# A graph network's merge stages: TensorE's table values loaded into fixed registers after a group's products instead of ahead of them

**Profiler page.** One profiled execution on the slowest core, in us unless ns is written; L12 is line 12 of the kernel. 1 busy time (PEld: TensorE's weight loads), 2 busy tenths in 40 slices (PEclk: granted clock), 3 DMA queues, 4 the chain that ended last, 5 costly groups with the idle time before them and its releaser, 6 DMA issues. The chain is left out here.

```text
span 6056.1 us, 109515 instructions
## 1 busy us (share of the span) xinstructions
PE 4411.4 (73%) x20702; PEld 3139.7 (52%) x20703; DVE 3463.6 (57%) x11447; ACT 2393.6 (40%) x5908; POOL 3488.0 (58%) x3294
## 2 busy tenths in 40 slices
PE   1998467666677754566659999997555669888887
PEld 1888344444444443555546777775444535444444
DVE  4998155555555546666652333333666558777776
ACT  1999134444444434434333333332111124333343
POOL 2776684444567873433555222453646667777776
PEclk9999677777767656778779999998666679999898
DMA  4998444444444534544444444442655434444445
GB/s 84 323 329 289 101 97 113 111 104 100 110 112 116 117 77 119 143 123 132 126 124 137 123 127 123 133 125 77 143 112 130 103 79 129 119 118 117 115 110 104
DMA packets 949427, 783.23 MB, mean 129 GB/s; under 512 B 86768, under 2 KB 805645, under 8 KB 948974
## 3 DMA queue, kind: packets, MB, share of 16 engines
q1 hardware_dynamic: 795038, 568.31, 31.9%
q0 software_dynamic: 139104, 197.12, 15.0%
q10 hardware_dynamic: 14832, 13.51, 1.2%
HBM read 430.30 MB, written 359.82 MB: 130 GB/s over the span
## 5 line engine op out<-in xcount | busy, mean ns | idle before, releaser
L875 PE MATMUL relate_pm<-relate_mk,const_Wrel 128*128 128x512 f32 x1616 | 768.5, 632 | 33.9 <-DVE relate_mk L781 33.9
L1395 POOL DMA_INDIRECT norm_ring<-t_h,const_gidx x391 | 392.1, 1003 | 630.7 <-PE norm_sums L1448 461.2
L1517 POOL DMA_INDIRECT attend_ring<-t_node,const_gidx x392 | 399.4, 1019 | 510.6 <-PE attend_sums L1636 367.5
L1533 POOL DMA_INDIRECT attend_ring<-t_nodeq,const_qidx x392 | 623.9, 1592 | 119.5 <-issue 117.9
L1395 POOL DMA_INDIRECT weigh_ring<-t_h,const_gidx x391 | 379.2, 970 | 481.4 <-PE weigh_sums L1448 271.5
L738 POOL DMA_INDIRECT relate_got<-t_state,relate_gi x416 | 489.3, 1176 | 152.8 <-issue 124.6
L1395 POOL DMA_INDIRECT close_ring<-t_mix,const_gidx x391 | 392.4, 1003 | 304.8 <-PE close_sums L1448 118.1
L781 DVE SCALAR_TENSOR_TENSOR relate_mk<-relate_marks,relate_ehT 128x512 f32<-128x512 uint8 x808 | 501.9, 689 | 81.2 <-ACT relate_ehT L838 68.1
L875 PEld LDWEIGHTS relate_pm<-relate_mk,const_Wrel 128*128 128x128 f32 x1616 | 321.0, 204 | 413.0 <-issue 307.0
L1636 PE MATMUL attend_sums<-attend_ring,attend_pick 128*128 x1568 | 514.8, 491 | 0.1
L750 POOL DMA_INDIRECT t_sums<-relate_row,relate_si x392 | 436.9, 1115 | 126.5 <-issue 118.6
(11 more groups left out here) (294 smaller groups left out, 10127.4 us busy)
## 6 DMA issues: line engine op xcount, KB each, us to landing
t_node<-enter_hp SPq DMA_DIRECT2D x97, 512.0 KB
t_state<-close_xo SPq DMA_DIRECT2D x97, 260.0 KB
relate_x<-t_state SPq DMA_DIRECT2D x97, 260.0 KB
t_sums<-const_zeros SPq DMA_DIRECT2D x97, 258.0 KB
relate_ag<-t_sums SPq DMA_DIRECT2D x97, 258.0 KB
enter_x<-in_x_dram SPq DMA_DIRECT2D x97, 256.0 KB
t_xb<-enter_xb SPq DMA_DIRECT2D x97, 256.0 KB, 3.3
t_nodeq<-enter_hq SPq DMA_DIRECT2D x97, 256.0 KB
```

The lines of the kernel that those rows point to most:

```text
L875: te.matmul(self.pm[g.half % len(self.pm)][:, :], self.c["Wrel"][:, r, :], self.mk[:, r % self.MK], start=r == 0, stop=r == self.R - 1).th ...
L1395: pl.indirect_dma_start(out=self.ring[:, (t % RING) * D:(t % RING + 1) * D], out_offset=None, in_=self.table[:, :], in_offset=bass.Indirec ...
L1517: pl.indirect_dma_start(out=self.ring[:, (t % RING) * 2 * D:(t % RING + 1) * 2 * D], out_offset=None, in_=self.table[:, :], in_offset=bass ...
L1533: pl.indirect_dma_start(out=self.ring[:, (t % RING) * 2 * D + D:(t % RING + 1) * 2 * D], out_offset=None, in_=self.side_table[:, :], in_of ...
```

**Old kernel.**

| what | us |
|---|---|
| median of three runs (6066.56 to 6072.24) | 6071.48 |
| profiled execution: its time / its span | 6057.82 / 6056.1 |
| attend, 650 to 2330: TensorE busy, granted clock | 1102.46, 0.69 |
| weigh, 2330 to 3150: TensorE busy, granted clock | 487.37, 0.79 |
| norm, 3150 to 4180: TensorE busy, granted clock | 984.51, 0.98 |
| close, 4180 to 4850: TensorE busy, granted clock | 383.04, 0.67 |
| relate, 4850 to 6056: TensorE busy, granted clock | 1001.89, 0.91 |

**Task.**

```python
h = relu(layernorm(x))
# layer 0 (attend): edge weight from both ends, then a sum over incoming edges
aggr = segment_sum(sigmoid(relu(ef @ We1 + be1) @ We2 + be2)[:, 0][:, None] * h[row], col, n)
# layer 1 (weigh): mean of x[src] * edge_weight;  layer 2: two mean-aggregations (norm, close)
agg = segment_sum(x[src] * edge_weight[:, None], dst, n) / maximum(deg, 1)[:, None]
# layer 3 (relate): 8 relation matrices, segment_sum; another path, not touched
```

**Change tried.** The table becomes one row of 32 values (128 bytes) per group: node tile, ring place, bank place, eight each, and the count of rows (or, in attend, quads of tiles) to wait for. A row for the group past the last, of zeros, is added. TensorE holds a group's values in registers allocated once per stage; `next_route` loads the next group's behind the products, and the first group's are loaded at the start of the stage. Each use copies the register first (`snap`). The count of groups that a block needs (`pace`) is also read after the block's loop, for the block that follows, on TensorE and VectorE. The old code's separate reads of `far` (and TensorE's of `quads`) go.

```diff
 def products(self, te, i):
-    j = i * -1 + (SLICES - 1)
-    if not isinstance(i, int):
-        j = te.snap(j)
-    far = te.value_load(self.c["far"][0:1, bass.ds(j, 1)], min_val=1, max_val=ET - 1)
-    _, offsets = self.ph.nc.values_load_multi_w_load_instructions(
-        self.c["routes"][0:1, bass.ds(j, 1), 0:2, :].rearrange("p j k h -> p (j k h)"),
-        engines=[mybir.EngineType.PE], min_val=0, max_val=(RING - 1) * D, ...)
-    outs = [self.ph.nc.s_assert_within(v, 0, (4 * Q - 1) * P, ...) for v in offsets[SPAN:]]
-    te.wait_ge(self.rows_done, far)
+    te.wait_ge(self.rows_done, te.snap(self.needed))
     for half in range(2):
         te.wait_ge(self.pick_done, i * 2 + (half + 1))
         for h in range(SPAN // 2):
             k = half * (SPAN // 2) + h
-            last = te.matmul(self.sums[:, bass.ds(outs[k], P)], self.pick[:, k], self.ring[:, bass.ds(offsets[k], D)], ...)
+            row, out = self.places_of(te, k)
+            last = te.matmul(self.sums[:, bass.ds(out, P)], self.pick[:, k], self.ring[:, bass.ds(row, D)], ...)
         last.then_inc(self.half_done, 1)
+    self.next_route(te, i + 1)

+def next_route(self, te, i):
+    lo, hi = self.FIELDS
+    j = self.within(i * -1 + SLICES, SLICES, "a group of steps or the one past the last")
+    te.reg_load(self.route, self.c["routes"][0:1, bass.ds(j, 1), lo:hi].rearrange("p j k -> p (j k)"))
+    te.reg_alu(self.needed, self.rows_wanted, 1, ALU.max)
+
+def places_of(self, te, k):
+    return (self.within(te.snap(self.ins[k]), (RING - 1) * D, "..."),
+            self.within(te.snap(self.outs[k]), (4 * Q - 1) * P, "..."))

 def paced(self, eng, work):
     count = eng.alloc_register(...)
+    pace = eng.alloc_register(...)
     eng.reg_mov(count, 1)
+    eng.reg_load(pace, self.c["pace"][0:1, 0:1])
     def until(g):
-        pace = eng.value_load(self.c["pace"][0:1, bass.ds(g.n, 1)], min_val=1, max_val=SLICES)
-        with eng.While(lambda: eng.snap(count) < pace):
+        with eng.While(lambda: eng.snap(count) < eng.snap(pace)):
             work(eng, eng.snap(count))
             eng.reg_add(count, count, 1)
+        eng.reg_load(pace, self.c["pace"][0:1, bass.ds(g.n + 1, 1)])

-c["routes"] = ph.sb("routes", [1, SLICES, 3, SPAN], I32)
-c["far"] = ph.sb("far", [1, SLICES], I32)
-c["pace"] = ph.sb("pace", [1, SLICES], I32)
+c["routes"] = ph.sb("routes", [1, 1 + SLICES, 4 * SPAN], I32)
+c["pace"] = ph.sb("pace", [1, SLICES + 1], I32)
```

More of the change, by code:

```diff
@@ L1183, in _ @@
             sp.wait_ge(stored, 64)
-            for k, kind in enumerate((0, 1, 3)):
-                sp.dma_start(c["routes"][0:1, :, k, :], s["rtab"][kind:kind + 1, 0:SLICES * SPAN]
+            for k, kind in enumerate((3, 0, 1)):
+                sp.dma_start(c["routes"][0:1, 1:, k * SPAN:(k + 1) * SPAN],
+                             s["rtab"][kind:kind + 1, 0:SLICES * SPAN]
                              .rearrange("k (j h) -> k j h", h=SPAN)).then_inc(rows_in, 16)
@@ L1262, in _ @@
             dve.tensor_copy(n8f[:, :], n8[:, :]).then_inc(n8_done, 1)
-            dve.tensor_scalar(c["far"][:, :], t8[:, :], -1.0, float(ET - 1), ALU.mult, ALU.add)
+            dve.memset(c["routes"][:, 0, :], 0)
+            dve.tensor_scalar(c["routes"][:, 1:, 3 * SPAN], t8[:, :], -1.0, float(ET - 1), ALU.mult, ALU.add)
             dve.drain()
@@ L1268, in _ @@
             dve.memset(c["quads"][:, 0:QUAD_LEAD], EG)
+            dve.memset(c["pace"][:, SLICES:], SLICES)
+            dve.drain()
+            dve.tensor_copy(c["routes"][:, 1:, 3 * SPAN + 1], c["quads"][:, QUAD_LEAD:])
             dve.wait_ge(n8_spread, 1)
@@ L1275, in _ @@
             dve.wait_ge(need_turned, 1)
-            dve.tensor_copy(c["pace"][:, ::-1], pN[0:1, P:P + SLICES])
+            dve.tensor_copy(c["pace"][:, SLICES - 1::-1], pN[0:1, P:P + SLICES])
             dve.wait_ge(turned, 1)
@@ L1408, in picks @@
         if not isinstance(i, int):
-            column = dve.snap(column)
+            column = self.within(dve.snap(column), (SLICES - 1) * SPAN, "the first step of a group")
         half_span = SPAN // 2
@@ L1429, in picks, with within, registers @@
             last.then_inc(self.pick_done, 1)
-    def products(self, te, i):
-        j = i * -1 + (SLICES - 1)
-        if not isinstance(i, int):
-            j = te.snap(j)
-        far = te.value_load(self.c["far"][0:1, bass.ds(j, 1)], min_val=1, max_val=ET - 1)
-        _, offsets = self.ph.nc.values_load_multi_w_load_instructions(
-            self.c["routes"][0:1, bass.ds(j, 1), 0:2, :].rearrange("p j k h -> p (j k h)"),
[L1439 to L1442, removed]
-        te.wait_ge(self.rows_done, far)
+    def within(self, value, most, why):
+        return self.ph.nc.s_assert_within(value, 0, most, skip_runtime_bounds_check_because=why)
+    FIELDS = (SPAN, 3 * SPAN + 1)
+    def next_route(self, te, i):
[3 more added lines that the diff above has]
+        te.reg_alu(self.needed, self.rows_wanted, 1, ALU.max)
+    def registers(self, te):
+        lo, hi = self.FIELDS
+        name = self.ph.nc.make_name(f"{self.ph.name}_route")
+        self.route = [te.alloc_register(f"{name}_{k}") for k in range(hi - lo)]
+        self.needed = te.alloc_register(f"{name}_needed")
+        self.ins, self.outs, self.rows_wanted = self.route[0:SPAN], self.route[SPAN:2 * SPAN], self.route[2 * SPAN]
+    def places_of(self, te, k):
+        return (self.within(te.snap(self.ins[k]), (RING - 1) * D, "a count modulo the ring, times 128"),
+                self.within(te.snap(self.outs[k]), (4 * Q - 1) * P, "a count modulo 16, times 128"))
+    def products(self, te, i):
+        te.wait_ge(self.rows_done, te.snap(self.needed))
         for half in range(2):
@@ L1447, in products @@
                 k = half * (SPAN // 2) + h
-                last = te.matmul(self.sums[:, bass.ds(outs[k], P)], self.pick[:, k], self.ring[:, bass.ds(offsets[k], D)],
+                row, out = self.places_of(te, k)
+                last = te.matmul(self.sums[:, bass.ds(out, P)], self.pick[:, k], self.ring[:, bass.ds(row, D)],
                                  start=False, stop=False, skip_group_check=True)
             last.then_inc(self.half_done, 1)
+        self.next_route(te, i + 1)
     def clear(self, te, g):
@@ L1458, in paced @@
         count = eng.alloc_register(f"{self.ph.name}_{self.ph.nc.make_name('slices')}")
+        pace = eng.alloc_register(f"{self.ph.name}_{self.ph.nc.make_name('pace')}")
         eng.reg_mov(count, 1)
+        eng.reg_load(pace, self.c["pace"][0:1, 0:1])
         def until(g):
-            pace = eng.value_load(self.c["pace"][0:1, bass.ds(g.n, 1)], min_val=1, max_val=SLICES)
-            with eng.While(lambda: eng.snap(count) < pace):
+            with eng.While(lambda: eng.snap(count) < eng.snap(pace)):
                 work(eng, eng.snap(count))
                 eng.reg_add(count, count, 1)
+            eng.reg_load(pace, self.c["pace"][0:1, bass.ds(g.n + 1, 1)])
         return until
@@ L1470, in tensor_start @@
             self.clear(te, Block(n, 0, n))
+        self.registers(te)
+        self.next_route(te, 0)
         self.products(te, 0)
@@ L1571, in scale_quad, with quads_wanted @@
         last.then_inc(self.quad_done, 1)
-    def quads_wanted(self, eng, i, lead=0):
-        j = i * -1 + (SLICES - 1 + QUAD_LEAD - lead)
+    def quads_wanted(self, eng, i):
+        j = i * -1 + (SLICES - 1)
         if not isinstance(i, int):
-            j = eng.snap(j)
+            j = self.within(eng.snap(j), SLICES - 1, "a group of steps")
         return eng.value_load(self.c["quads"][0:1, bass.ds(j, 1)], min_val=1, max_val=EG)
@@ L1592, in work @@
         def work(dve, i):
-            wanted = self.quads_wanted(dve, i, QUAD_LEAD)
+            wanted = self.quads_wanted(dve, i)
             with dve.While(lambda: dve.snap(quads) < wanted):
@@ L1607, in until @@
             pace = act.value_load(self.c["pace"][0:1, bass.ds(g.n, 1)], min_val=1, max_val=SLICES)
-            wanted = self.quads_wanted(act, act.snap(pace + -1), QUAD_LEAD)
+            wanted = self.quads_wanted(act, act.snap(pace + -1))
             with act.While(lambda: act.snap(quads) < wanted):
@@ L1612, in scalar_start, with registers @@
         return until
-    def products(self, te, i):
[L1616 to L1628, removed]
+    FIELDS = (0, 3 * SPAN + 2)
+    def registers(self, te):
+        super().registers(te)
+        self.tiles_of, self.ins, self.outs = (self.route[k * SPAN:(k + 1) * SPAN] for k in range(3))
+        self.rows_wanted = self.route[3 * SPAN + 1]
+    def products(self, te, i):
+        te.wait_ge(self.quad_done, te.snap(self.needed))
         for half in range(2):
@@ L1632, in products @@
                 k = half * (SPAN // 2) + h
-                te.matmul(self.degrees[:, bass.ds(tiles_of[k], 1)], self.pick[:, k].bitcast(BF16)[:, 1::2],
+                row, out = self.places_of(te, k)
```

(6 more changed lines are left out.)

**Effect.** Change in run time: -3.9%.

The changed kernel takes 5828.59 us (median of four runs, 5821.77 to 5845.73), the kernel before 6069.06 beside it: a ratio of 0.9612, interval 0.9595 to 0.963.

A forecast was written before the change was run, and what follows sets the result against it. In attend it took TensorE as the engine the rest waits for, with GpSimd's floor at about 1240 us. Gains of 150 (attend), 45 (close) and 15 (weigh) sum to 210 us, from 6071 to about 5860 us, range 5690 to 5995.

The forecast's parts named there:

- The one part that the forecast credited: TensorE fetching the next group's table values after sending this group's products: 210 us over attend, close and weigh.
- TensorE's reads pass while 5.2 us of products and the matmuls behind them are worked off: Attend: the sequencer runs ahead of the array, hiding 2 of 3.81 us per block, over 76 blocks 150 us.
- the gap is 25 table values read one after another, about 0.15 us each: Attend, ahead of the products: 3.81 us without TensorE work per block, put down to the sequencer's table reads.
- in weigh the reads were mostly covered already, 15 us: Weigh: TensorE waits 252.6 us for picks after its reads, so only 15 us was to be gained.
- the clear of a bank goes out behind the reads: Loss: the clear letting ScalarE move a block goes later; with slow sending, some 2 us, about 6220 us; slower 0.08.
- Close, forecast at -45 us: Close: issue gaps on the weight loads shrink, but vector picks and gathers are close behind; 45 us gained.
- The 294.3 us of issue: Close: issue gaps on the weight loads, from which the forecast took a gain of 45 us.
- norm gains nothing: Norm: TensorE is never idle, so its reads are already covered; gain of nothing.

**Why the forecast of 5860 us was right in its number and wrong in its cause.**

**The main cause.** The gain comes from sequencer work that no longer stands ahead of the products and picks, and not from reading the table behind the products. Adding the parts one after another, by medians:

- the number of groups per block read behind the block ahead on VectorE, without its check: 6069 to 5951, -118 us
- the same on TensorE: to 5901, -49 us
- table rows of 128 bytes, fixed registers, register copies, no checks of indexes: to 5913, +11 us, no more than the series differ
- the separate read of how many rows to wait for gone, with its range checks: to 5739, -173 us
- the table read behind the products instead of ahead: to 5829, +89 us

The runs come from two series whose kernels before differ by 10 us (6069 and 6060), and the first four steps, which cross between them, are good to about that. The one part that the forecast credited costs 89 us here; the two that it did not price bring 340. That the forecast still came within 31 us of the measured 5829 is luck. The parts were taken in this one order: the table read moved behind the products alone, with the other reads left ahead of them, was not run, so what it would be worth by itself in the kernel before stays open.

**That TensorE's reads pass while 5.2 us of products and the matmuls behind them are worked off, so that 2 of the 3.81 us ahead of the products stay hidden, 150 us in attend.** This is the step that failed. Attend did lose 129 us, but with the table read put back ahead of the products it is as short (1509 against 1516 us). The cover vanished with the gap: the products had taken 5.2 us at a granted clock of 0.50 (1.2 GHz), after 3.8 us of idle time. Without that gap they run at 1.00 (2.4 GHz) and take 3.4 us in a block taken from the trace, and the sequencer, which now copies registers for each step, needs 3.1 us to send them (959.19 to 962.28 in its own records) where it had needed 2.1 in a block of the kernel before (1539.03 to 1541.17). It has no lead left; its next table read of 2.17 us and the read of the block's count of 0.31 us, with the branches between them, lie open as 3.07 us ahead of the next matmul: 232.1 us over the stage, in place of 268.7 ahead of the products. The forecast took its cover from a duration that its own change would shorten. Nor did the matmuls behind the products cover anything: the sequencer sends them after the reads, and the first of them starts at 965.88 us, when the count's read, begun at 965.51, is over.

**That the gap is 25 table values read one after another, about 0.15 us each.** Wrong: the trace has the table read as one instruction, 1.62 us for 24 values. The rest of the gap was separate reads, checks and branches. Taking one such read with its checks away is worth 173 us over four stages, which the forecast did not see because it had shared the gap out among the values.

**That in weigh the reads were mostly covered already, 15 us.** For TensorE's table read it was right that little was to be gained: to have it behind even costs 26 us in weigh. But weigh lost 81 us, since VectorE's read of the number of groups stood ahead of the picks that TensorE waits for; moved behind on VectorE alone it shortens weigh by 99 us, and VectorE's wait ahead of the picks falls from 143.1 to 43.5 us. The forecast took the 252.6 us that TensorE waited for picks as cover for TensorE's reads, and did not ask what VectorE did in that time.

**That the clear of a bank goes out behind the reads.** Named as a loss, and it is one: the clears of weigh and close wait 110.6 and 100.2 us for the sequencer, against 28.5 and 7.1 with the table read ahead, and the stages are 26 and 30 us longer. Close, forecast at -45 us, came to -23. The 294.3 us of issue that the forecast started from there are idle time of the weight loads; the matmuls of close themselves waited 19.7 us for issue and 171.3 us for picks.

**That norm gains nothing.** Nearly: +8 us as changed, and 28 us more than with the table read ahead. The clears of norm wait 20.7 us for issue as changed and 3.2 with the table read ahead; where the rest comes from was not traced.

**Why TensorE's count read helps in one kernel and harms in the other.** Behind the products the read of the block's count saves 49 us, together with its dropped check, where the table is still read ahead (in the kernel before, in the block at 1539 us, the products are sent off by 1541.17, and the array begins the next matmul at 1544.34), and costs 50 us where the table is read behind them as well and the lead is gone: read ahead again, the wait behind attend's products falls from 232.1 to 158.9 us. This agrees with one finite lead; no run varied the lead by itself. How the 118 us on VectorE divide between place and dropped check was not measured in the kernel before; in the changed kernel the place alone is worth 53 us.

**What to carry to other kernels.**

Before moving a read behind work that should cover it, compare how long the engine takes to do that work with how long the sequencer takes to send it, at the clock that the work will have once the gap ahead of it is gone: only the difference covers anything, and work that is sent after the read covers nothing. Look up the sequencer's own rows of a line before pricing an idle stretch marked "issue": the number of separate reads, checks and branches can weigh as much as the bytes read. When an engine waits for another's result, look first for small reads ahead of that result on the other engine.

**What the runs showed of the hardware that was not expected.**

Faster products made no shorter stage here: attend's products took 3.28 us as changed, from the first start to the last end in the median of the 98 groups, and 5.42 with the table read ahead, where the stage's mean granted clock is 0.71 in place of 0.78, and attend lasted 1516 and 1509 us. The idle time and the lower clock moved to the matmuls behind the products: one line of these, busy 138.8 us in all in the kernel before (L1906) and 130.5 with the table read ahead, is busy 185.2 us as changed (L1933).

A read into registers takes longer with every value: in the kernel before 0.31 us for one, 1.11 for 16 and 1.62 for 24, as changed 1.36 for 17 and 2.12 for 26 of the longer row; the last is 0.081 us a value against 0.068 for the 24. Why the value got dearer no run told apart.

TensorE's sequencer runs far ahead of a slow array: in the kernel before it had sent the eight steps of a group 3.2 us before the array came to the matmul behind them (1541.17 against 1544.34). The Trainium skill, "TensorE: Matmul & The Clock Gate", section "Architectural detail: the array is 16× 32×32, not 1× 128×128", gives TensorE's queue 64 entries and those of ScalarE, VectorE and GpSimd 8 on this chip; the trace agrees in that TensorE's sequencer ran that far ahead, but no run here shows the number.
